# A recurrent layer beside a mixture of experts: the expert pass in a new order, the threshold search in 15 rounds, evacuations one round later

**Trace summary.** One profiled execution on the slowest core, in us unless ns is written; L12 is line 12 of the kernel. 1 busy time (PEld: TensorE's weight loads), 2 busy tenths in 40 slices (PEclk: granted clock), 3 DMA queues, 4 the chain that ended last, 5 costly groups with the idle time before them and its releaser, 6 DMA issues.

```text
span 568.3 us, 6269 instructions
## 1 busy us (share of the span) xinstructions
PE 452.1 (80%) x2106; PEld 264.8 (47%) x2106; DVE 414.1 (73%) x751; ACT 257.0 (45%) x396; POOL 344.2 (61%) x253
## 2 busy tenths in 40 slices
PE   1878778777656789987988998898799899999900
PEld 1454345454542343743644555374365455566600
DVE  7586999988964597699589679869957946715206
ACT  3574352321112556437456564643745555445503
POOL 4960862450028788588588778868848866623440
PEclk9966999998896798998999999899899999999965
DMA  8206760000152821762392293166229214332239
GB/s 218 75 1 156 197 148 1 1 2 18 57 185 60 187 68 25 166 175 20 91 211 65 50 220 100 22 161 168 40 77 224 66 30 97 84 86 33 20 52 262
DMA packets 46785, 55.70 MB, mean 98 GB/s; under 512 B 4833, under 2 KB 39073, under 8 KB 45729
## 3 DMA queue, kind: packets, MB, share of 16 engines
q1 hardware_dynamic: 35488, 46.37, 30.7%
q0 software_dynamic: 11264, 8.92, 10.4%
HBM read 42.43 MB, written 12.85 MB: 97 GB/s over the span
## 4 chain that ended last, share of the span: by engine, by line
PE 58%; ACT 14%; DVE 12%; issue 6%; POOL 5%; DMA 3%; POOLq 0%; SPq 0%; DVEq 0%; ACTq 0%
PE pY L1348 9%; PE pG L1338 8%; PE pU L1339 7%; PE pR L1165 5%; PE pR L1233 4%; PE pO L1191 3%; PE pR L1225 2%; ACT second L1036 2%; PE pY L1255 2%; PE pR L1178 2%; PE pG L1244 2%; POOL second L440 2%; PE pU L1245 2%; ACT L1013 2%; PE pR L1206 2%
## 5 line engine op out<-in xcount | busy, mean ns | idle before, releaser
L449 POOL DMA_INDIRECT moe_sum<-y,idx x64 | 114.8, 1793 | 71.1 <-DVE y L750 56.3
L428 POOL TENSOR_TENSOR state<-state,k_sb 128x512 f32<-128x512 f32 x64 | 96.5, 1532 | 7.4 <-DVE state L579 3.3
L1036 ACT ACTIVATE second<-pG,ex_bias 128x512 f32<-128x512 f32 x64 | 44.0, 688 | 104.0 <-PE pU L1339 104.0
L562 DVE TENSOR_TENSOR_SCAN state<-dec,state 128x512 f32<-128x512 f32 x64 | 88.6, 1384 | 1.3 <-POOL state L428 1.2
L1338 PE MATMUL pG<-second 128*128 128x512 f32 x128 | 72.7, 652 | 10.9 <-issue 7.1
L743 DVE SCALAR_TENSOR_TENSOR second<-pU,ex_bias,second 128x512 f32<-128x512 f32 x64 | 47.0, 736 | 39.1 <-PE pY L1348 24.8
L571 DVE TENSOR_TENSOR rs<-r,state 128x512 f32<-128x512 f32 x64 | 69.3, 1082 | 0.2
L1339 PE MATMUL pU<-second 128*128 128x512 f32 x128 | 67.3, 608 | 0.0
L440 POOL DMA_INDIRECT second<-row_table,idx x32 | 37.3, 1165 | 45.0 <-DVE idx L734 36.1
L1348 PEld LDWEIGHTS pY<-second 128*128 128x128 f32 x512 | 59.6, 192 | 7.2 <-issue 6.7
L1348 PE MATMUL pY<-second 128*128 128x128 f32 x512 | 59.7, 275 | 0.0
(11 more groups left out here) (167 smaller groups left out, 784.4 us busy)
## 6 DMA issues: line engine op xcount, KB each, us to landing
state<-v_dram SPq DMA_DIRECT2D x8, 2048.0 KB, 12.5
second<-in_ex_gu SPq DMA_DIRECT2D x16, 512.0 KB, 3.4
second<-in_ex_dn SPq DMA_DIRECT2D x16, 256.0 KB, 3.7
row_table<-xa SPq DMA_DIRECT2D x8, 288.0 KB, 8.8
state<-in_x SPq DMA_DIRECT2D x4, 512.0 KB, 5.8
v_dram<-v_sb SPq DMA_DIRECT2D x8, 256.0 KB
moe_sum<-y SPq DMA_DIRECT2D x8, 256.0 KB, 2.3
xa<-in_x SPq DMA_DIRECT2D x8, 256.0 KB, 14.3
```

What stands on the lines that cost most here:

```text
L428: G.tensor_tensor(kvS[:, i, 1:SEG + 1], vb[:, VPOS[i], :], k_sb, ALU.mult).then_inc(kv_ready, 1)
L449: G.indirect_dma_start(moe_sum[:, :], bass.IndirectOffsetOnAxis(ap=idx[:, e * NB + q:e * NB + q + 1], axis=0), y[:, e % 2, q, :], None, co ...
L562: V.tensor_tensor_scan(kvS[:, i, 1:SEG + 1], dec[c % 2], kvS[:, i, 1:SEG + 1], kvS[:, i, 0:1], ALU.mult, ALU.add).then_inc(scan_done, 1)
L1036: A.activation(sg[:, f % 2, :], pG[f % 2][:, :], ACT.Silu, bias=ex_bias[:, 0, e * NF + f:e * NF + f + 1]).then_inc(sg_ready, 1)
```

**Old kernel.**

| | before |
|---|---|
| median of 3 runs | 568.35 us |
| profiled execution, its own time and its span | 570.13 us, 568.3 us |
| mean granted TensorE clock | 0.926 |
| busy: PE, DVE, ACT, POOL | 80%, 73%, 45%, 61% of the span |
| 100 to 120 us (search): PE, DVE, ACT busy | 15.38, 19.06, 5.73 us of 20 |
| 140 to 160 us (list): PE, DVE, ACT busy | 15.49, 18.92, 2.99 us of 20 |
| 400 to 450 us (pass): PE, DVE, ACT busy | 45.45, 39.67, 27.30 us of 50 |
| 550 to 568 us (end): PE, DVE busy, DMA share | 0, 9.90 us of 18, 0.87 |
| chain that ended last, by engine | PE 58%, ACT 14%, DVE 12%, issue 6%, POOL 5% |

**Computes.**

```python
xn = layernorm(x)                                   # x: 2 x 2048 x 128
# recurrent layer
h = rms_norm(xn, ln1_w); xx = shift(h) - h
r, k, v = (h + xx*mu_r) @ Wr, (h + xx*mu_k) @ Wk, (h + xx*mu_v) @ Wv
g = silu((h + xx*mu_g) @ Wg)
decay = exp(-exp(w0 + tanh((h + xx*mu_w) @ wA) @ wB))
# 16 heads of 8: o_t = r_t (S + u k_t v_t); S = decay_t * S + k_t v_t
o = groupnorm(o) * gn_w + gn_b
s = xn + (o * g) @ Wo
s = s + gelu(rms_norm(s, ln2_w) @ ffn_w1) @ ffn_w2
# mixture: each of 16 experts takes its 512 best tokens of 4096
scores = sigmoid(xn @ gate_w.T)
topk_score, topk_ids = top_k(scores.T, 512)
eo = silu(xin @ gw + gb) * (xin @ up_w + up_b)      # xin = xn[topk_ids], F = 512
eo = (eo @ down_w + down_b) * topk_score
m = scatter_add(eo, topk_ids) + shared_expert(xn)
out = x + s * silu(m)
```

**Patch.** The search: 15 rounds instead of 30 steps. Scores are split into a high and a low part, and each round tries three thresholds: VectorE counts one, ScalarE the other two by sums of signs. The shared expert's steps lag a round behind, its products go to separate buffers (`shared_hid`), and the last four segments' shared output is added within the bias sums, the last of them after the list. The pass: the decay moves from the middle to step 1, the gate to step 4, the squares of the second norm go from VectorE to ScalarE, and the feed-forward ends in its own pass. The end: the last feed-forward stands behind the last down projection, whose output is scaled and scattered block by block. Weight loads wait for gate/up and down apart.

```diff
+                def narrow(r):
+                    v.wait_ge(total_ready, r)
+                    link.step(V.tensor_scalar(met[:, :], pU[1][:, 0:3], -6.0 * CAP - 1.0, 0.0, ALU.is_ge, ALU.add,
+                                              accum_out=passed[:, :]))
+                    link.step(V.tensor_scalar(base[:, r % 2:r % 2 + 1], passed[:, :], -UNITS[r - 1],
+                                              base[:, (r - 1) % 2:(r - 1) % 2 + 1], ALU.mult, ALU.add))
-                def search_step(j):
...
+                def search_round(r):
+                    if r:
+                        narrow(r)
+                    now = base[:, r % 2:r % 2 + 1]
...
+                    V.tensor_scalar(thr[:, :], steps[:, r, :], now, None, ALU.add).then_inc(thr_ready, 1)
+                    v.wait_ge(thr_ready, r + 1)
+                    V.tensor_scalar(gt, eq, thr[:, 0:1], -0.5 * SEG - 1.5 * P - 0.0625, ALU.is_le, ALU.add,
                                     accum_out=cnt[:, 0:1]).then_inc(count_ready, 1)
...
+                def signs(r):
+                    act.wait_ge(thr_ready, r + 1)
+                    for i in (1, 2):
+                        ins = A.activation(junk.bitcast(F16)[:, (i - 1) * SEG:i * SEG], eq, ACT.Sign, scale=-1.0, bias=thr[:, i:i + 1],
+                                           accum_out=cnt[:, i:i + 1])
+                    ins.then_inc(signs_counted, 1)
...
+                def total(r):
+                    pe.wait_ge(count_ready, r + 1)
+                    pe.wait_ge(signs_counted, r + 1)
+                    X.matmul(pU[1][:, 0:3], segones[:, :], cnt[:, 0:3], start=True, stop=True).then_inc(total_ready, 1)
...
# TensorE, search
-                for j in range(NBITS):
-                    total(j)
+                for j in range(NWORK):
+                    r = j // 2
+                    if j % 2 == 0:
+                        total(r)
+                    if j % 2 and r >= 6 and r % 2 == 0 and r < 6 + 2 * EARLY:
+                        shared_down((r - 6) // 2)
+                    if j % 2 and r >= 3:
+                        shared_up((r - 3) // 2, (r - 3) % 2)
...
# list: bias sums
+                    if q < 2:
+                        bias_sum(2 * q)
+                        bias_sum(2 * q + 1)
+                    else:
+                        bias_sum(q + 2)
                     list_quarter(q)
                 spread_list()
+                bias_sum(NSEG - 2)
+                pe.wait_ge(idx_ready, 1)
+                bias_sum(NSEG - 1)
...
# VectorE, residual: the sums of squares leave it for ScalarE
-                    for b in range(NB):
-                        V.tensor_tensor_reduce(h2[:, b, :], x2[:, b, :], x2[:, b, :], 1.0, 0.0, ALU.mult, ALU.add,
-                                               ms[:, 0, b:b + 1]).then_inc(ms_ready, 1)
...
+                def squares_of_rows(c):
+                    after(act, taken["WO"], c + 1)
+                    for b in range(NB):
+                        A.activation(h2[:, b, :], x2[:, b, :], ACT.Square, accum_out=ms[:, 0, b:b + 1]
+                                     ).then_inc(ms_ready, 1)
...
# ScalarE, pass
                         if i == 1:
+                            silu_step(e, f)
+                            if c < NSEG:
+                                tanh(c)
                             log_var(p - 1)
                             rstd(p - 1)
+                            if c < NSEG:
+                                decay(c)
...
+                        if i == 4:
+                            silu_step(e, f)
+                            squares_of_rows(p - 1)
+                            if c < NSEG:
+                                gate_next(c)
...
+                        if i == 6:
                             h2_out(p - 1)
+                            silu_step(e, f)
+                            if not tail:
+                                x_out(e + 1)
+                                gelu(p - 1)
...
# TensorE, pass
                         if i == 1:
-                            if p >= 2:
-                                ff2(fin - 1, *([(taken["V"], c + 1)] if going else []))
...
+                            if going:
+                                lora_out(c)
...
+                        if i == 6:
+                            ff1(fin, 0, (taken["C"], c + 1) if going else (taken["FO"], p - 1))
+                            turn_x(e + 1)
+                            ff1(fin, 1)
                         if i == 7:
...
+                            add_o(p, 1)
+                            ff2(fin)
...
# TensorE, end
                 expert_down(E - 1)
+                ff1(last, 0, (taken["FO"], last))
+                ff1(last, 1)
+                ff2(last)
...
# VectorE, end
                 hid_step(*prev(NSTEP))
+                scale_last()
                 block_out(last)
-                scale_y(E - 1)
```

More of the change, by code:

```diff
@@ L38 @@
 SHIGH, SLOW = 32, 16
-NBITS = 30
+LOW = 14
+ROUNDS = 15
+HIGH_ROUNDS = 8
+UNITS = tuple(4.0 ** (HIGH_ROUNDS - 1 - r) * 2 ** LOW for r in range(HIGH_ROUNDS)) + tuple(
+    4.0 ** (ROUNDS - 1 - r) for r in range(HIGH_ROUNDS, ROUNDS))
+NWORK = 2 * ROUNDS
 EPS_LN, EPS_RMS, EPS_GN = 1e-5, 1e-6, 1e-5
@@ L90, in build @@
         seglow = sb("seglow", [P, P])
-        bits = sb("bits", [P, NBITS], I32)
+        steps = sb("steps", [P, ROUNDS, 3])
         tokval = sb("tokval", [P, NB * P], F16)
@@ L300, in build @@
         pY_taken = sem("pY_taken")
-        w_loaded = [sem(f"w_loaded{i}") for i in range(2)]
+        gu_loaded = [sem(f"gu_loaded{i}") for i in range(2)]
+        dn_loaded = [sem(f"dn_loaded{i}") for i in range(2)]
+        last_made = sem("last_made")
+        last_ready = sem("last_ready")
         gathered = [sem(f"gathered{i}") for i in range(EP)]
@@ L323, in build, with shared_hid @@
         m_all = moe.rearrange("p (s b) c -> p s b c", b=NB)
+        EARLY = NSEG // 2
+        def shared_hid(n, f):
+            if n < EARLY:
+                return gl[:, 2 * (n % 2) + f, :]
+            return xnT[:, n, :] if f else gl[:, n - EARLY, :]
         NSTEP = E * NF
@@ L340, in _, with load_gu, load_dn @@
             def _(sp):
-                def load_expert(e):
+                def load_gu(e):
+                    if e >= 2:
+                        after(sp, gu_made, (e - 1) * NF)
+                    sp.dma_start(wx[:, e % 2, 0:2, :], d["ex_gu"][e:e + 1]
+                                 .rearrange("o p a f -> (o p) a f")).then_inc(gu_loaded[e % 2], 16)
+                def load_dn(e):
                     if e >= 2:
                         after(sp, y_made, e - 1)
[L345 to L349, removed]
+                    sp.dma_start(wx[:, e % 2, 2, :], d["ex_dn"][e:e + 1]
+                                 .rearrange("o p f -> (o p) f")).then_inc(dn_loaded[e % 2], 16)
                 def spread_v(c):
@@ L387, in _ @@
                 sp.wait_ge(list_ready, 1)
-                load_expert(0)
-                load_expert(1)
+                for e in range(2):
+                    load_gu(e)
+                    load_dn(e)
                 sp.wait_ge(table_written, TABLE)
@@ L392, in _ @@
                     e0 = 2 * (p - 1)
+                    if p >= 2:
+                        load_gu(e0 + 1)
                     if p + 1 < NSEG:
@@ L444, in scatter @@
                 def scatter(e, *blocks):
-                    after(pool, y_ready, e + 1)
+                    if e < E - 1:
+                        after(pool, y_ready, e + 1)
                     after(pool, dram_written, e * 16 * NB)
                     for q in blocks:
+                        if e == E - 1:
+                            pool.wait_ge(last_ready, q + 1)
                         G.indirect_dma_start(moe_sum[:, :],
@@ L456, in shared_prod @@
                     after(pool, shu_ready, 2 * n + f + 1)
-                    G.tensor_tensor(shs[:, f, :], shs[:, f, :], shu[:, f, :], ALU.mult).then_inc(shared_hid_ready, 1)
+                    if 2 <= n < EARLY:
+                        after(pool, pY_made, n - 1)
+                    if n >= EARLY and f == 0:
+                        after(pool, pY_made, 3 if n < EARLY + 2 else 4)
+                    G.tensor_tensor(shared_hid(n, f), shs[:, f, :], shu[:, f, :], ALU.mult).then_inc(shared_hid_ready, 1)
                 def ln_pow(q):
@@ L643, in search_step @@
-                def search_step(j):
[L644 to L649, removed]
+                link = Count(linked, v)
+                def narrow(r):
[4 more added lines that the diff above has]
+                                              base[:, (r - 1) % 2:(r - 1) % 2 + 1], ALU.mult, ALU.add))
@@ L752, in scale_y, with scale_last @@
                                     ALU.mult).then_inc(y_ready, 1)
+                def scale_last():
+                    e = E - 1
+                    after(v, dram_written, e * 16 * NB - 16 * NB)
+                    for b in range(NB):
```

(140 more changed lines are left out.)

176 lines of the change are left out of this document (92 added, 84 removed).

**Outcome.** Run time went up by 1.4%.

The changed kernel took 577.96 us (median of 5 runs, 572.07 to 578.37) against 569.94 us for the kernel before beside it: ratio 1.0135, 95% interval 1.0094 to 1.0175. That is 1.35% slower, clear of the noise but inside the 2% up to which two kernels count here as the same; 536 us was forecast. (The 569.94 us is the median of five runs, the 568.35 us of the profile before that of the first three.) The profiled execution took 572.07 us, the fastest of the five; a second profile of the same kernel, further down, took 574.95 us.

What follows compares the result with a forecast made beforehand. Three stages were taken to bound the kernel in turn: a nearly full VectorE in the search, TensorE's waits in the expert passes, and the last feed-forward at the end. 568 - 14 - 12 - 6 - 2 = 534 us; predicted 536, range 523 to 552.

Steps and rivals of the forecast that it cites:

- The search, 14 us of gain: Token search: 15 rounds at about 29 us replace 30 steps at 48 us; 20 us leave VectorE, 14 us taken as gain.
- The list, 2 us: Before the token list: fewer bias sums stand ahead of it, gaining 2 us.
- The end, 6 us: Kernel end: the last feed-forward and its output go behind the last down projection, off the path, gaining 6 us.
- The passes, 2 us gained in each: Expert passes: mid-pass table loads go, against a new GELU wait of some 2.7 us; 2 us a pass, 12 in all.
- the removed wait for the gate: Mid-pass: TensorE waits 2.25 us for the gate's evacuation behind two 1.28 us table loads; moving the decay removes those loads.
- the relief of VectorE: Expert passes: the change relieves VectorE of the sums of squares; no separate size given.
- The sentence on the other side: Slower, about 574 us, if rounds wait for both sign passes and the GELU wait halves TensorE's clock each pass; slower 0.06.

**Why the prediction was wrong.**

The forecast was 568 - 14 (search) - 12 (passes) - 6 (end) - 2 (list) = 534 us, given as 536. The search came out, the list and the end did not reach the total, and the passes went the other way, which decides.

- **The search, 14 us of gain: nearly right.** The last round's total was read at 125.3 us before and at 112.3 us after, 13.0 us earlier; in three later profiles of the same search it was 114.9 to 116.0 us, so the gain is 9 to 13 us. VectorE's busy time up to that point fell by 23.6 us (79.75 to 56.18), forecast as 20. That the scalar engine had room for its two sign passes was wrong: they took 1.5 us a round, ended after VectorE's count in all 15 rounds, and TensorE stood idle for them in nine, 16.9 us in all. The gain came in spite of it.
- **The list, 2 us: did not come.** From there to the finished list of tokens it takes 42.3 us, before 41.1. Its later part, in which the bias sums now number four instead of six beside VectorE's one-hot tiles, did get shorter (26.1 to 22.1 us); the part ahead of it grew from 15.0 to 20.2 us. There two of VectorE's operations on 128 x 512 tiles took 1.64 and 1.75 us, where the same two took 0.69 and 0.68 before, while GpSimd multiplied for the shared expert; another went the other way (1.66 to 0.75 us), and no run isolates this.
- **The end, 6 us: its step came, its time did not.** The last feed-forward stands behind the last down projection and costs nothing there: that stretch went from 30.7 to 29.1 us. But the last pass, from the thirteenth down projection to the last, went from 52.8 to 56.8 us: TensorE's idle time in it grew from 2.5 to 9.9 us, by the GELU's wait and by waits of up to 1.94 us for the normalised rows. No run has the new end with the old passes.
- **The passes, 2 us gained in each: the step that failed.** From the first down projection to the last the kernel needs 14.0 us more, although 6.5 us of TensorE's work left that stretch: TensorE idles 20.5 us longer. The forecast priced the new wait of the feed-forward for the GELU at 2.7 us, and it measured 2.69 (0.97 before); but it took the removed wait for the gate (2.25 us), its slow matmuls and the relief of VectorE as more than that. It left out that the new wait too is followed by matmuls at half clock (3.44 us for four, 1.88 usual), and that the denser order makes five other evacuations late: bank C by VectorE 1.65 us, the K projection by ScalarE 1.24, the normalised rows by ScalarE 1.08, and two of 0.4. A pass had 5.1 us of waits before and 7.5 after, at equal busy time. The relief of VectorE did not come either: its squares (26.1 us over all passes) left, but the product r times u times k, moved beside GpSimd's multiplications, took 4.2 us instead of 0.75 in five passes, and the scans grew from 1.31 to 1.54 us on average, so VectorE was busy for 248.41 us of the stretch where it had been 246.66.

**The main cause** of the slower kernel is the order in step 6 of each pass: the second half of the feed-forward's first matrix stands behind the next tile's transpose, copy and a GELU table load of 1.28 us, and TensorE, idle for 2.69 us, then runs at half clock in most passes. With the GELU put ahead of that copy and nothing else changed, the kernel took 561.17 us, 16.8 us less than the changed kernel and 1.5% less than the kernel before. With a function that needs no table load in GELU's place it took 559.96 us, and the granted clock of the pass rose from 0.97 to 1.00 in both. With the passes and the end of before and the new search it took 560.78 us, so the loss lies in the passes and the end. The GELU's order is not all of it: of the 13.5 us that four middle passes lost together, its move took back 8.4 in the profiles; with it they still take 49.1 us each, where 47.8 was the mean before and 46 the forecast.

The sentence on the other side named this (the GELU wait halving the clock, about 574 us), beside a second cause, rounds that wait for the sign passes. Both came, the first in most passes; but the second did not cost the search its gain, so it is in part luck that the measured 578 us lie near 574. A slower kernel was given 6 chances in 100; as both sides were priced from the same rows, that was too few.

VectorE is the next limit. With VectorE's evacuation of bank C alone moved forward the kernel took 571.43 us, 6.5 us less than the changed kernel. With this move and the GELU's together it took 571.47 us, no better, where at most 553 was expected if the gains added up: VectorE's last product ended 0.6 us later in the pass than with the GELU's move alone, TensorE waited 2.51 us for it, and the clock fell behind that wait. VectorE's 512-column product took 2.7 us instead of 0.7 when GpSimd's multiplication ran beside it. The Trainium skill ("SBUF — State Buffer", section "SBUF: two separate sides") states that a VectorE instruction with two SBUF inputs and a GpSimd one that reads SBUF share a port pair, which the one that starts first holds for its whole length. The trace agrees that VectorE waits for the whole of GpSimd's work: a scan of 1.28 us took 3.89 us and ended 1.08 us after two multiplications of GpSimd that took 2.49 us, and the product ended 0.55 us after a multiplication of 1.85 us. By the records VectorE's instruction had started first in both, by 0.3 us. From the down projection to that last product VectorE is busy without a pause, so the longer product r times u times k may be what holds the pass at 49.1 us; no run moves it back, so this is not shown.

What stays open: how much of the remaining 25 us between 561.17 us and the forecast is VectorE's and how much the other late evacuations', and what costs the executions of 577 to 578 us their last 3 us.

**What to carry to other kernels.**

When a pass is reordered, list every evacuation that TensorE will meet and who does it, and price the new waits as carefully as the removed ones: a wait taken out of one place is worth only what the next one in line leaves. Before a second matmul group into the same bank, the activation that frees the bank should not queue behind a copy that itself waits for TensorE, least of all with a table load in front. And a wait costs more than itself where the matmuls behind it run at half clock, as they did here behind 27 of 37 waits of 2.25 to 2.69 us, unless another engine sets the length of the pass anyway. Work moved away from an engine relieves it only if what remains does not collide: look at how long its other instructions take in their new places.

**What the runs showed of the hardware.**

- The clock after a wait is not fixed: after the same wait of 2.69 us in the same pass of the same kernel, four matmuls took 1.96 us in one execution and 3.75 us in another, with a granted clock of 1.00 and 0.88 in the stretch. The middle passes whose longest wait was 1.7 us kept a clock of 1.00 in two kernels; near the end of one of them it fell behind a wait of 1.72 us.
- The list, by the same instructions, was finished at 154.6 us in one profile and at 158.3 us in another; the granted clock from 60 to 80 us was 1.00 and 0.83.
- A VectorE product of 128 x 512 took 0.75 us alone and 4.21 us where it began beside three multiplications of GpSimd of 3.73 us together; it ended 0.56 us after the last of them.
- Ln and then Exp cost a table load each in both kernels, tanh after SiLU none. The Trainium skill ("ScalarE: Activation LUTs", section "Table sets: the hidden batching unit") states that one set holds both exponential and logarithm; no run here shows such a set in use: the loads before them were 1.28 us each.
